# Multiplying the identity by itself ahead of waits of TensorE, in the middle of a transformer block

## What was changed

Seven new units `c` stand in TensorE's list between the old ones, whose order is kept. They hold 6, 4, 4, 3, 4, 8 and 6 multiplications of the 128x128 f32 identity by itself, 35 in all, and write to the first 128 columns of a bank, where nobody reads them. Each opens its bank like any other unit and so waits for that bank's last reader; what uses the bank next doesn't wait for a fill. The bank entries of the other units stay as they were, and so do the lists of the other engines.

```diff
+FILLS = (6, 4, 4, 3, 4, 8, 6)
...
+    "c": [("fill", n) for n in range(len(FILLS))],
...
 PE_ORDER = (
     "KKVVVKVmvKvmvrvvMvvfkvkrkskkqkMkKkKqkqkfkwkRRqqvqvqmKvKvvqrmvVsvVrVfVwvVqVqmqVqmrsVVVVrfVmfsfmsrowrs"
     "foMfsKKRMKKKsKKMKoRoFRFMSFySMRgFgFSSFgRMFgRSFOSSSnOOgOgnnnnnnynnnngggNgggNNNNNNNUUNNNUUUUUUUUU"
...
+    "KKVVVKVmvKvmvrvvMvvfkvkrkskkqkMkKkKqkqkfkwkRRqqvqvqmKvKvvqrmvVsvVrVfVwvVqVqmqVqmrsVVVVrfVcmfcscfmsro"
+    "cwrsfcocMcfsKKRMKKKsKKMKoRoFRFMSFySMRgFgFSSFgRMFgRSFOSSSnOOgOgnnnnnnynnnngggNgggNNNNNNNUUNNNUUUUUUUUU"
 )
...
 PE_BANKS = (
...
+    "6 0127 0145 2 7 6 2 0145 2 2367 0145 2 2 0 0167 2345 0 1 6 7 7 2 3 0145 7 7 0237 1 0145 2 3 0 "
...
             def released(u, g):
 
                 kind, n, *x = u
+                if kind == "fill":
+                    return
...
-            def keep_busy(n):
+            def keep_busy(n, bank=FILL_BANK):
 
                 for _ in range(n):
-                    mm(ps[:, FILL_BANK, 0:P], ident[:], ident[:], start=True, stop=True)
+                    mm(ps[:, bank, 0:P], ident[:], ident[:], start=True, stop=True)
+
+            def fill(n):
+                keep_busy(FILLS[n], open_bank(("fill", n)))
```

More of the change, by code:

```diff
@@ L101 @@
 PE_ORDER = (
-    "KKVVVKVmvKvmvrvvMvvfkvkrkskkqkMkKkKqkqkfkwkRRqqvqvqmKvKvvqrmvVsvVrVfVwvVqVqmqVqmrsVVVVrfVmfsfmsrowrs"
-    "foMfsKKRMKKKsKKMKoRoFRFMSFySMRgFgFSSFgRMFgRSFOSSSnOOgOgnnnnnnynnnngggNgggNNNNNNNUUNNNUUUUUUUUU"
+    "KKVVVKVmvKvmvrvvMvvfkvkrkskkqkMkKkKqkqkfkwkRRqqvqvqmKvKvvqrmvVsvVrVfVwvVqVqmqVqmrsVVVVrfVcmfcscfmsro"
+    "cwrsfcocMcfsKKRMKKKsKKMKoRoFRFMSFySMRgFgFSSFgRMFgRSFOSSSnOOgOgnnnnnnynnnngggNgggNNNNNNNUUNNNUUUUUUUUU"
 )
@@ L879, in _ @@
             work = {"q": queries, "max": max_unit, "row": max_rows, "score": score, "sums": weighted_sums,
-                    "wsum": weight_sums, "wo": output_projection, "x2": x2_transposed, "gu": gate_up, "dn": down}
+                    "wsum": weight_sums, "wo": output_projection, "x2": x2_transposed, "gu": gate_up, "dn": down,
+                    "fill": fill}
             pe.wait_ge(ident_ready, 2)
```

## The program it belongs to

```python
def reference(x, Wq, bq, Wk, bk, Wv, bv, Wo, bo, w_gate, w_up, w_down):   # x: (4, 512, 512)
    # 32 heads of 16, causal
    h = layernorm(x)
    q, k, v = (split_heads(h @ W.T + b) for W, b in ((Wq, bq), (Wk, bk), (Wv, bv)))
    scores = where(causal, einsum('bhqd,bhkd->bhqk', q, k) / sqrt(16), -inf)
    att = softmax(scores)
    x = x + einsum('bhqk,bhkd->bhqd', att, v).merge_heads() @ Wo.T + bo
    # gated layer of 1376, weights rounded to -1, 0, 1 times their mean size
    def bitlinear(x, w):
        scale = mean(abs(w))
        return x @ (round(clip(w / (scale + 1e-5), -1, 1)) * scale).T
    h = layernorm(x)
    return x + bitlinear(bitlinear(h, w_gate) * bitlinear(h, w_up), w_down)
```

## The kernel as it stood

| | before |
|---|---|
| time, median of 3 | 140.8 us (140.53 to 141.6) |
| span of the profiled execution, cores | 136.7 to 140.4 us |
| busy on the slowest core (core 4) | TensorE 130.0 us (93%), VectorE 79.3, ScalarE 80.3, GpSimd 57.2 |
| TensorE's granted clock, core 4, by stretch | 58 to 62 us 0.96; 62 to 66 us 0.61; 66 to 70 us 1.00; 70 to 74 us 0.74; 74 to 78 us 0.83; elsewhere 0.99 to 1.00 |
| the same, core 7 | 1.00 in every stretch from 50 to 82 us |
| TensorE busy from 55 to 85 us | cores 1 and 2: 26.2 us of 30; core 5: 25.5 |
| mean granted clock of the cores | cores 5 and 7: 1.000; core 0: 0.986; cores 1, 2, 3, 4, 6: 0.974 to 0.976 |

### Profiler output for the unedited kernel

The page is one execution under the profiler, slowest core; times in us unless marked ns, Lnnn a source line. Parts: engine busy times, 40 slices in busy tenths (PEclk is TensorE's granted clock), DMA queues, the critical chain, the costliest instruction groups (busy, mean ns, idle before and its releaser), DMA issues.

```text
span 140.4 us, 4027 instructions; the slowest of 8 cores (136.7 to 140.4 us)
## 1 busy us (share of the span) xinstructions
PE 130.0 (93%) x1574; PEld 98.2 (70%) x1574; DVE 79.3 (56%) x257; ACT 80.3 (57%) x138; POOL 57.2 (41%) x115
## 2 busy tenths in 40 slices
PE   5989979999999999779779997999999999999992
PEld 5978845768776876556265545889978766499981
DVE  0681256907448849396873996795375366432221
ACT  4035020499899997768874888727957603224310
POOL 7530000400499789423993016315554321203330
PEclk9999999999999999977977999999999999999999
DMA  4999999999999800000000000000000000010002
GB/s 123 192 309 285 361 324 314 325 290 298 306 399 385 282 29 5 0 5 0 0 2 5 0 0 0 5 5 0 5 5 0 5 5 0 0 75 5 2 5 75
DMA packets 5602, 15.54 MB, mean 111 GB/s; under 512 B 624, under 2 KB 880, under 8 KB 5456
## 3 DMA queue, kind: packets, MB, share of 16 engines
q1 hardware_dynamic: 5584, 15.28, 34.2%
HBM read 14.76 MB, written 0.52 MB: 109 GB/s over the span
## 4 chain that ended last, share of the span: by engine, by line
PE 76%; DVE 11%; issue 4%; DMA 4%; POOL 1%; SPq 1%; DVEq 0%
PE ps L861 14%; PE ps L782 10%; PE ps L771 9%; PE ps L795 9%; PE ps L810 8%; PE ps L823 7%; PE ps L874 7%; PE ps L758 5%; DVE ps L565 4%; DMA xa<-in_xk 4%; PE ps L840 3%; PE ps L802 2%; DVE stats L663 1%; POOL probs L399 1%; DVE mx L565 1%
## 5 line engine op out<-in xcount | busy, mean ns | idle before, releaser
L565 DVE CUSTOM_DVE_ANT_0 ps<-ps,future 128x256 f32<-128x256 f32 (+1 forms) x64 | 33.7, 589 | 14.3 <-PE ps L795 14.3
L466 ACT ACTIVATE probs<-ps 128x384 f32<-128x384 f32 (+1 forms) x32 | 20.9, 702 | 14.2 <-PE ps L810 14.1
L399 POOL TENSOR_SCALAR_AFFINE_SELECT probs<-probs 128x128 f32<-128x128 f32 (+1 forms) x48 | 15.2, 338 | 27.8 <-ACT probs L466 27.8
L771 PE MATMUL ps<-xT,wk_sb 128*128 128x256 f32 x64 | 19.1, 412 | 0.0
L782 PE MATMUL ps<-wv_sb,xT 128*128 128x256 f32 x64 | 18.0, 393 | 0.0
L810 PEld LDWEIGHTS ps<-q_sb,k_sb 32*128 32x128 f32 x384 | 12.8, 190 | 7.2 <-issue 5.6
L795 PE MATMUL ps<-k_sb,q_sb 32*128 32x256 f32 (+1 forms) x128 | 15.6, 555 | 2.2 <-DVE mx L565 0.8
L810 PE MATMUL ps<-q_sb,k_sb 32*128 32x128 f32 (+1 forms) x384 | 14.7, 282 | 2.7 <-issue 1.0
L771 PEld LDWEIGHTS ps<-xT,wk_sb 128*128 128x128 f32 x64 | 11.6, 198 | 4.4 <-issue 2.8
L425 POOL TENSOR_TENSOR il<-inter,ih 128x256 f16<-128x256 f32 (+1 forms) x12 | 7.5, 629 | 15.2 <-ACT ih L510 15.2
L782 PEld LDWEIGHTS ps<-wv_sb,xT 128*128 128x128 f32 x64 | 11.2, 189 | 3.5 <-issue 1.8
(11 more groups left out here) (82 smaller groups left out, 248.7 us busy)
## 6 DMA issues: line engine op xcount, KB each, us to landing
wg_sb<-in_wg SPq DMA_DIRECT2D x4, 688.0 KB, 17.0
wu_sb<-in_wu SPq DMA_DIRECT2D x4, 688.0 KB, 24.5
wd_sb<-in_wd SPq DMA_DIRECT2D x5, 512.0 KB, 14.6
xa<-in_xk SPq DMA_DIRECT2D x4, 256.0 KB, 4.3
wv_sb<-in_wv SPq DMA_DIRECT2D x1, 1024.0 KB, 10.1
wo_sb<-in_wo SPq DMA_DIRECT2D x1, 1024.0 KB, 25.9
wk_sb<-in_wk SPq DMA_DIRECT2D x1, 768.0 KB, 11.9
wq_sb<-in_wq SPq DMA_DIRECT2D x1, 768.0 KB, 13.5
```

What stands on the lines that cost most here:

```text
L399: pool.affine_select(out=part, in_=part, compare_op=ALU.is_ge, fill=0.0, base=SHARE - 1, pattern=[[0, part.shape[1]], [SHARE, DIAG]], chan ...
L466: act.activation(probs[qt][t % PROBS[qt]][:, 2 * n:2 * n + 2, 0:SCOLS[qt]], ps[:, bank:bank + 2, 0:SCOLS[qt]], ACT.Exp, scale=HD ** -0.5). ...
L565: dve.tensor_tensor_reduce(out=part, in0=part, in1=future[:, lo:L], scale=1.0, scalar=NEG, op0=ALU.add, op1=ALU.max, accum_out=mx[e][:, qt ...
L771: i = mm(unit_bank(("kK"[half], n))[:, 0:LQ], qk_weight(wk0_sb, wk_sb, n, c), xT[:, c, LQ * half:LQ * half + LQ], start=(c == 0), stop=(c ...
```

## A guess before measuring

TensorE and VectorE wait for each other in turn at about 57 to 69 us, and most cores then lose clock. 140.4 less 3.4, plus 3.0, less 0.5 gives 139.5 us; predicted 139.6 us timed, range 137.9 to 141.7.

## Measured

The edit cost 2.3% of the run time.

The kernel after took 144.63 us (median of 4 runs, 144.56 to 144.88), the kernel before beside it 141.2 us: a ratio of 1.0228, 95% interval [1.0168, 1.0287]. It is slower, clear of noise, by some 2.3%; whether the loss is over 2% the interval leaves open. Ratios here are taken over fast runs alone and so can differ from the quotient of the medians beside them.

A forecast was written before the change was run, and what follows sets the result against it.

The forecast's parts named there:

- Clock: Fills at about 57 to 69 us hold TensorE's clock up everywhere; the slowest core gains up to 3.4 us.
- Level: Whole kernel: 139.5 us in the profile's terms, a little above in the timed median, predicted as 139.6 us.
- The floor: Core 7, same work as the slowest core, kept clock 1.000 and took 137.0 us against 140.4.
- Length: TensorE's fills: about 0.21 us for each multiplication, so 35 take some 7.4 us.
- Cover: Five TensorE waits can take fills: 3.2 us in all, about 1.2 us more counting the drain ahead of each.
- No cover: Groups of 3 and 4 ahead of weight sum and output projection meet hardly any wait; some 3 us in all push back.
- Recovery: Behind the fills, little can take up VectorE's later maxima: perhaps 0.5 us at later waits.
- strongest way to a slower kernel: Fills don't stop the clock drop, or put it off to near 80 us; their 3 to 4 us stay: about 143.0 us.

## Review

### Why the prediction was wrong

The measured cause, stated outright: the 35 multiplications (the fills) lengthen TensorE's work by 5.0 us in the stretch from the value projection ahead of the first to the score unit behind the last, at about 57 to 75 us of the program (12.4 us before, on the cores that kept their clock, became 17.4 on all eight), and the clock that they hold up is worth only 1.4 us in the median. The kernel before took 139.64 us in the mean of the 4 of 25 executions in which all eight cores kept the full clock, and 141.02 in the median of all; 139.64 plus 5.0 is the 144.63 measured. With the seven groups left empty, waits for banks included, the time was that of before (ratio 1.0011), so it is the multiplications themselves. With only 12 of them, placed where TensorE waits, the clock held just as well, that stretch grew by 0.1 us, and the kernel took 139.62 us, 1.4 us under the median of the kernel before (ratio 0.9866, interval [0.9814, 0.9917]).

The prediction forecast 139.6 us, with a small gain. Its steps:

- **Clock: the fills hold TensorE's clock up on all cores.** Right. Before, the slowest core's granted clock read 0.61 from 62 to 66 us, 0.74 from 70 to 74 us and 0.83 from 74 to 78 us of the profiled execution; after, all cores averaged 0.997 or more. These readings mix the 2.4 GHz level and the 1.2 GHz level, and the drops came behind a run of short waits of TensorE, of which the longest was 1.0 us. The section "A second HAM failure mode: psum-queue depth-cycling" of the Trainium skill's page "TensorE: Matmul & The Clock Gate" tells of a kernel whose clock goes up and down because TensorE idles briefly again and again between groups of matmuls; the trace agrees.
- **Clock: that is worth 3.4 us.** The term was mis-sized. The prediction set the slowest core of one profiled execution (140.4 us, clock 0.975) against its second-fastest core (137.0 us, clock 1.000). That was an execution with much loss: six of eight cores had lost clock, and a span of 140.4 us stands for a time of 142.2. In the median the loss is 1.4 us (141.02 us less the 139.64 at full clock). And the comparison took in 0.7 us that has nothing to do with the clock: the slow core had come to the fills at 57.49 us, the other at 56.76.
- **Level, the step from span to time: a span of 139.5 us is a timed 139.6.** Wrong by 1.75 us. In every execution the time is 1.8 to 1.9 us above the slowest core's span. The median beside the profile, 140.8 against 140.4, hid this, since the profile was of a slower execution than the median. The floor, the span that would be left with no clock lost and no fills, was set too low as well: at full clock the slowest of eight cores spans 137.8 us (139.64 less 1.85), not 137.0.
- **Length: one multiplication takes 0.21 us, 35 take 7.4.** Too short. They take 0.248 us from start to start, 8.7 us in all. The 0.21 came from a group of three shown as 0.83 us long, less a guessed 0.2 us in which the next unit may already start. The group of three in the changed kernel is shown as 0.83 us too, and the unit behind it starts 0.66 us after it, so that allowance was 0.17. In the groups of the change each multiplication costs 0.22 (3 in 0.66 us) to 0.27 us (4 in 1.09).
- **Cover: 4.4 us of them hide in waits.** 3.7 us did. The group of 6 ahead of the maxima took 1.43 us and made them 0.55 later; the group of 4 ahead of the sums hid nothing (1.0 us lost of 1.09), because it writes to the bank that VectorE was still reading, the very bank that the sums write to. It sat out the last 0.33 us of the wait that it was to fill, and began only when the sums could have begun too.
- **No cover: the groups of 3 and 4 ahead of the weight sum and the output projection meet no wait.** Right: they took 0.66 and 1.00 us and added 0.67 and 0.99 to the lag; the short wait between them took back 0.29.
- **Recovery: 0.5 us is given back later.** On core 7 0.2 us was, and the times show nothing of it: 144.63 less 139.64 us is all of the 5.0 us that the stretch grew.

Length, cover and recovery make a cost of 5.0 us where the sum had 2.5 (3.0 pushed back, less 0.5). The 2.5 us too little there, the level (1.75 us) and the floor (0.8 us) make up the 5.0 us between forecast and measurement. The direction failed in the weighing: the cost was put at 2.5 us and the gain at 3.4, and they were 5.0 and 1.4.

Splitting the groups shows that the fault isn't one place alone. The 16 that stand outside the waits lengthened the stretch by 2.75 us (142.48 us), the other 19 by 1.34 us (140.81 us). The prediction's strongest way to a slower kernel, a drop of the clock that the fills don't stop or only put off (143.0 us), was not what happened: no core's clock fell, and the loss is all length.

### What to carry to other kernels

Fills on TensorE are worth only what the granted clock costs in the median execution, so sort the executions by their cores' clocks before pricing them, and compare with the executions that lost none. Take their length from start to start, give each wait no more than fits between the last unit's issue and the end of the wait, and give units that don't wait none; a fill needs a bank that is already free, or it waits along with the unit behind it. Set a time against a time and a span against a span, from the same execution.

### What the runs showed of the hardware

- Few multiplications sufficed. Twelve in four places kept every core at 0.998 or more in all four executions, and so did 16 placed outside the main waits in all ten, with waits of 0.72, 0.46 and 1.14 us left open. The kernel before lost clock on some core in 20 of its 24 executions below 143 us. So the waits left open did not bring the clock down there. How few would still do wasn't tried.
- The loss in this stretch comes in steps. A core that lost clock averaged 0.986 to 0.988 or 0.974 to 0.976, but for the two executions of over 160 us, in which a whole die read 0.82 to 0.87. Within the stretch a core that lost some needed 13.6 us or 14.4 instead of 12.4. Which cores lose differs between executions of the same kernel. Nor does the timeline of TensorE up to there tell: in the profiled execution before, cores 3 and 5 agree to within 0.02 us from 40 us on up to the first slow unit (60.60 and 60.61 us), and core 3 then loses clock while core 5 keeps it. What decides it for a core wasn't found. Core 3, then core 5:

```profile
56.52 0.70 PE L782 MATMUL ps<-wv_sb,xT 128*128 128x256 f32 x2
...
60.60 1.13 PE L810 MATMUL ps<-q_sb,k_sb 32*128 32x128 f32 x16 [0.61 <-DVE mx L565]
```

```profile
56.53 0.70 PE L782 MATMUL ps<-wv_sb,xT 128*128 128x256 f32 x2
...
60.61 0.67 PE L810 MATMUL ps<-q_sb,k_sb 32*128 32x128 f32 x16 [0.61 <-DVE mx L565]
```
